# Gathers of the one-head attention spread over look-up, softmax and aggregation, and the softmax taken off the GpSimd queue

**Trace summary.** How to read it: one execution, slowest core, us unless ns; L and a number is a source line. 1 busy time by engine, 2 the same in 40 slices (tenths; PEclk the granted TensorE clock), 3 DMA queues, 4 the chain that set the end, 5 groups by cost and what they waited for, 6 DMA issues and landing times. The chain is left out here.

```text
span 3403.8 us, 58640 instructions
## 1 busy us (share of the span) xinstructions
PE 2157.7 (63%) x11420; PEld 1304.9 (38%) x11420; DVE 2326.7 (68%) x6583; ACT 1463.7 (43%) x5138; POOL 2038.7 (60%) x2210
## 2 busy tenths in 40 slices
PE   3555868767763777638266764577777667267773
PEld 2222545533652333317244332233333356233331
DVE  5763979769697776565477556955555569877656
ACT  2233434420425999853343433300000042399985
POOL 2567777750434777725677773277777634377773
PEclk9766989889886998866599786767677778699977
DMA  2044989875541333417233341033333345033343
GB/s 55 0 151 146 302 260 292 274 233 153 160 142 39 106 106 106 144 44 258 70 105 106 105 144 56 31 104 105 106 105 106 90 137 172 24 106 106 105 141 93
DMA packets 285026, 433.04 MB, mean 127 GB/s; under 512 B 56453, under 2 KB 221252, under 8 KB 284740
## 3 DMA queue, kind: packets, MB, share of 16 engines
q0 software_dynamic: 95232, 261.03, 25.0%
q1 hardware_dynamic: 161736, 146.25, 14.7%
q10 hardware_dynamic: 27772, 22.75, 2.1%
HBM read 345.00 MB, written 84.83 MB: 126 GB/s over the span
## 5 line engine op out<-in xcount | busy, mean ns | idle before, releaser
L1309 POOL DMA_INDIRECT ring<-table,gidx_d x1568 | 1488.7, 949 | 856.0 <-issue 354.3
L1900 PE MATMUL ps<-ring,hot 128*128 x3328 | 1222.0, 489 | 581.7 <-ACT ring L1842 204.7
L1882 DVE TENSOR_TENSOR acc<-acc,ps 128x265 f32 (+2 forms) x1664 | 709.2, 426 | 582.7 <-PE ps L1900 479.0
L1900 PEld LDWEIGHTS ps<-ring,hot 128*128 128x128 f32 x3328 | 644.4, 224 | 1159.0 <-issue 1106.7
L1842 ACT ACTIVATE ring<-ring,edge_aux 128x64 f32<-128x64 f32 (+1 forms) x3528 | 955.8, 353 | 275.0 <-DMA ring<-table,gidx_d 268.9
L872 POOL DMA_INDIRECT sent<-rows,rank_i x416 | 419.5, 1008 | 140.6 <-issue 92.3
L1863 DVE TENSOR_SCALAR hot<-iota,local_d 128x128 f32<-128x128 f32 x1664 | 377.4, 307 | 15.8 <-issue 15.8
L1114 PE MATMUL ps_a<-back,hot_a 128*128 128x256 f32 x1024 | 315.7, 409 | 113.4 <-DVE hot_a L1032 111.8
L1255 ACT ACTIVATE dev<-var 128x25 f32<-128x25 f32 x3 | 0.7, 225 | 697.1 <-DVE var L154 697.1
L1107 PE MATMUL ps_e<-parts,hot_e 128*128 x1176 | 216.2, 303 | 70.5 <-ACT rows L865 48.9
L1043 DVE TENSOR_TENSOR x_sb<-x_sb,ps_a 128x256 f32 x512 | 215.4, 421 | 45.8 <-PE ps_a L1114 34.8
(11 more groups left out here) (300 smaller groups left out, 1641.2 us busy)
## 6 DMA issues: line engine op xcount, KB each, us to landing
back<-sent SPq DMA_DIRECT2D x512, 130.0 KB
ring<-table,gidx_d POOLq DMA_INDIRECT x1568, 2.8
hot_s<-one_hots SPq DMA_DIRECT2D x147, 128.0 KB
hot_d<-one_hots ACTq DMA_DIRECT2D x147, 128.0 KB
low<-low_rows SPq DMA_DIRECT2D x98, 128.0 KB, 5.0
one_hots<-hot SPq DMA_DIRECT2D x98, 128.0 KB
ring<-table SPq DMA_DIRECT2D x3, 3200.0 KB
sent<-rows,rank_i POOLq DMA_INDIRECT x416
```

Source lines behind the costliest of these rows:

```text
L1309: pool.indirect_dma_start(out=ring[:, c % SLOTS, 0:F], out_offset=None, in_=table, in_offset=bass.IndirectOffsetOnAxis(ap=gidx_d[:, c:c + ...
L1882: dve.tensor_tensor(acc[:, bass.ds(t, 1), 0:W], acc[:, bass.ds(t, 1), 0:W], ps[n % B][:, 0:W].unsqueeze(1), ALU.add).then_inc(added, 1)
L1900: nc.tensor.matmul(ps[n % B][:, 0:W], hot[:, b % 2, n % STEP_C, :], ring[:, bass.ds(slots[n % B], 1), 0:W].rearrange("p o w -> p (o w)"), ...
```

**Starting point.**

| what | before |
|---|---|
| median of 3 runs | 3405.94 us |
| the profiled execution, its span | 3405.07 us, 3403.8 us |
| DVE busy | 2326.7 us (68%) |
| PE busy | 2157.7 us (63%) |
| POOL busy | 2038.7 us (60%) |
| ACT busy | 1463.7 us (43%) |
| gathers into the ring (L1309), 1568 of them | 1488.7 us, 949 ns each |
| idle time ahead of the gathers | 856.0 us |
| granted clock of PE, mean | 0.811 |

**Reference program.**

```python
h = (x @ W).reshape(n, heads, -1)
al_s, al_d = einsum(h, a_src), einsum(h, a_dst)          # one value per node and head
e = leaky_relu(al_s[src] + al_d[dst], 0.2)
m = segment_max(e, dst)
ex = exp(e - m[dst])
denom = segment_sum(ex, dst)
out = segment_sum(h[src] * (ex / denom[dst])[:, :, None], dst)
```

**Modification.** For the one-head layer, 45 of the gathers are issued in `look_up`, 12 in `edge_softmax`, and 335 in `aggregate_rows`, where the first 15 need no free slot. The four-head layers keep 72 in `look_up`. POOL does nothing else in the softmax. The 24 terms are now transposed and spread over all chunks by a matmul with a one-hot of the beginnings (`begin_c`), and DVE adds the product to `at_dst`. ACT copies the last column of `edge_aux`, and DVE multiplies the middle ones. SyncE's loop in `look_up` is written out. Code for gathers ahead of the ring's 72 slots (`put_early` and what goes with it in `aggregate_rows`) is there, but with these values of REACH no layer issues any.

```diff
+    PASS = 12
+    REACH = {H: (72, 72), 1: (45, 57)}
...
-        begin_d = sb(top, "begin_d", [1, NT], i32)
+        begin_c = sb(top, "begin_c", [NT - 1, C], fp32)
...
+                        v.step(dve.tensor_scalar(begin_c[:, :], iota_x[0:NB, 0:C], key_col[0:NB, 0:1], -1.0, ALU.subtract, ALU.is_equal))
...
-        def for_begins(engine, body):
-
-            for t0 in range(0, NT - 1, 8):
-                n = min(8, NT - 1 - t0)
-                _, at = nc.values_load_multi_w_load_instructions(
-                    begin_d[0:1, t0:t0 + n], engines=(engine,), min_val=0, max_val=C - 1,
-                    skip_runtime_bounds_check_because="a place in the edge list, shifted")
-                for k in range(n):
-                    body(t0 + k, at[k])
-
-        def gather(pool, ring, table, c):
-            pool.indirect_dma_start(out=ring[:, c % SLOTS, 0:F], out_offset=None, in_=table,
-                                    in_offset=bass.IndirectOffsetOnAxis(ap=gidx_d[:, c:c + 1], axis=0)).then_inc(row_in[c % SLOTS], 16)
-
-        def look_up(nh, at_src, at_dst, beyond, ring, table):
+        gathered = [0] * SLOTS
+        landed = {}
+
+        def gather(pool, ring, table, c, place=None):
+
+            s = c % SLOTS if place is None else place
+            pool.indirect_dma_start(out=ring[:, s, 0:F], out_offset=None, in_=table,
+                                    in_offset=bass.IndirectOffsetOnAxis(ap=gidx_d[:, c:c + 1], axis=0)).then_inc(row_in[s], 16)
+            gathered[s] += 1
+            landed[c] = 16 * gathered[s]
+
+        def early_gathers(pool, ring, table, order, put_out):
+
+            for c in order:
+                k = c - SLOTS
+                if k >= 0:
+                    if k >= PASS:
+                        pool.wait_ge(put_out[k % PASS], 16 * (k // PASS))
+                    gather(pool, ring, table, c, SLOTS - PASS + k % PASS)
+                else:
+                    r = c - (SLOTS - PASS)
+                    if r >= 0 and put_out:
+                        pool.wait_ge(put_out[r], 16 * len(range(r, order_early(H)[1], PASS)))
+                    gather(pool, ring, table, c)
+
+        def order_early(nh):
+
+            n = max(0, REACH[nh][1] - SLOTS)
+            if not n:
+                return list(range(REACH[nh][1])), 0
+            return list(range(SLOTS - PASS)) + list(range(SLOTS, SLOTS + n)) + list(range(SLOTS - PASS, SLOTS)), n
+
+        def put_early(sp, ring, k, put_out):
+            sp.wait_ge(row_in[SLOTS - PASS + k % PASS], landed[SLOTS + k])
+            sp.dma_start(early_rows[k * P:(k + 1) * P, :], ring[:, SLOTS - PASS + k % PASS, 0:F]).then_inc(put_out[k % PASS], 16)
+
+        def look_up(nh, at_src, at_dst, beyond, ring, table, put_out):
...
+                order, n_early = order_early(nh)
+                order = order[:REACH[nh][0]]
+                puts = len([c for c in order if c >= SLOTS])
+                put_at = [36 + k * 6 // 11 for k in range(puts)]
+
+                @block.gpsimd
+                def _(pool):
+                    early_gathers(pool, ring, table, order, put_out)
+
                 @block.sync
                 def _(sp):
-                    with sp.Fori(0, PN // RING) as i:
-                        for r in range(RING):
-                            n = RING * i + r
-
-                            sp.wait_ge(src_product, per_piece * (n + 1))
-                            sp.nop(nofuse=True)
-                            sp.dma_start(hot_s[:, r, :], one_hots[0, bass.ds(n, 1), :, :].rearrange("o p e -> p (o e)")).then_inc(src_in[r], 16)
+                    for n in range(PN):
+                        sp.wait_ge(src_product, per_piece * (n + 1))
+                        sp.dma_start(hot_s[:, n % RING, :], one_hots[0, n, :, :]).then_inc(src_in[n % RING], 16)
+                        for k in range(puts):
+                            if put_at[k] == n:
+                                put_early(sp, ring, k, put_out)
+                    for k in range(puts):
+                        if put_at[k] >= PN:
+                            put_early(sp, ring, k, put_out)
...
-                @block.gpsimd
-                def _(pool):
-                    for c in range(SLOTS):
-                        gather(pool, ring, table, c)
...
+                    for h in range(nh):
+                        last = nc.tensor.transpose(ps[4][0:NT - 1, h * P:(h + 1) * P], beyond[:, :, h], ident[:, :])
+                    last.then_inc(beyond_turned, 1)
+                    pe.wait_ge(beyond_put, 1)
+                    pe.wait_ge(rows_taken, 1)
+                    for h in range(nh):
+                        last = nc.tensor.matmul(ps[h][:, 0:C], beyond_t[:, h * P:(h + 1) * P], begin_c[:, :], start=True, stop=True)
+                    last.then_inc(beyond_spread, 1)
...
+                    dve.sem_inc(rows_taken, 1)
                     runs()
                     dve.sem_inc(ran, 1)
+                    dve.wait_ge(beyond_spread, 1)
+                    for h in range(nh):
+                        v.step(dve.tensor_tensor(at_dst[:, :, h], at_dst[:, :, h], ps[h][:, 0:C], ALU.add))
+                    dve.wait_ge(sv, v.n)
...
-                    dve.wait_ge(dst_added, NT - 1)
...
-                    dve.sem_inc(top_made, 1)
                     dve.wait_ge(copied, 2)
                     v.link(dve.tensor_tensor(d, m, d, ALU.add))
                     v.link(dve.scalar_tensor_tensor(d, d, NEG_SLOPE, d, ALU.mult, ALU.max))
                     v.link(dve.tensor_tensor(s, s, d, ALU.subtract))
                     dve.sem_inc(ready, 1)
+                    v.link(dve.tensor_tensor(edge_aux[:, :, nh:2 * nh], top_src[:, :, 0:nh], is_last[:, :].unsqueeze(2).broadcast_to([P, C, nh]),
+                                             ALU.mult))
                     dve.wait_ge(exped, 1)
-                    dve.wait_ge(aux_made, 2)
+                    dve.wait_ge(aux_made, 1)
 
                 @block.gpsimd
                 def _(pool):
-                    def add_beyond(t, c):
-
-                        if t:
-                            pool.wait_ge(dst_added, t)
-                        pool.tensor_tensor(at_dst[:, bass.ds(c, 1), 0:nh], at_dst[:, bass.ds(c, 1), 0:nh], beyond[:, t:t + 1, :],
-                                           ALU.add).then_inc(dst_added, 1)
-
-                    for_begins(mybir.EngineType.Pool, add_beyond)
-                    pool.tensor_copy(edge_aux[:, :, 2 * nh], is_last[:, :]).then_inc(aux_made, 1)
-                    pool.wait_ge(top_made, 1)
-                    pool.wait_ge(copied, 2)
-                    pool.tensor_tensor(edge_aux[:, :, nh:2 * nh], top_src[:, :, 0:nh], is_last[:, :].unsqueeze(2).broadcast_to([P, C, nh]),
-                                       ALU.mult).then_inc(aux_made, 1)
+                    early_gathers(pool, ring, table, order_early(nh)[0][REACH[nh][0]:], put_out)
+
+                if put_out:
+                    @block.sync
+                    def _(sp):
+                        for k in range(len([c for c in order_early(nh)[0][:REACH[nh][0]] if c >= SLOTS]), order_early(nh)[1]):
+                            put_early(sp, ring, k, put_out)
...
+                    act.wait_ge(beyond_turned, 1)
+                    act.activation(beyond_t[:, 0:nh * P], ps[4][0:NT - 1, 0:nh * P], ACT.Copy).then_inc(beyond_put, 1)
+                    act.activation(edge_aux[:, :, 2 * nh], is_last[:, :], ACT.Copy).then_inc(aux_made, 1)
...
                     for c in range(begun, C):
                         if c >= SLOTS:
-                            pool.wait_ge(freed, c - SLOTS + 1)
+                            pool.wait_ge(freed, c - SLOTS - early + 1)
                         gather(pool, ring, table, c)
...
+            put_out = [sem(scope, f"put_out{r}") for r in range(PASS)] if order_early(nh)[1] else []
             with ExitStack() as rs:
                 with ExitStack() as st:
                     at_src = sb(st, "at_src", [P, C, nh], fp32)
                     at_dst = sb(st, "at_dst", [P, C, nh], fp32)
                     beyond = sb(st, "beyond", [P, NT - 1, nh], fp32)
-                    look_up(nh, at_src, at_dst, beyond, ring, table)
+                    look_up(nh, at_src, at_dst, beyond, ring, table, put_out)
                     edge_aux = sb(rs, "edge_aux", [P, C, 2 * nh + 1], fp32, side="right")
-                    edge_softmax(nh, at_src, at_dst, beyond, edge_aux)
+                    edge_softmax(nh, at_src, at_dst, beyond, edge_aux, ring, table, put_out)
                 acc = sb(rs, "acc", [P, NT, F + 2 * nh + 1], fp32)
-                return aggregate_rows(acc, table, ring, nh=nh, aux=edge_aux, begun=SLOTS, finish=finish)
+                return aggregate_rows(acc, table, ring, nh=nh, aux=edge_aux, begun=REACH[nh][1], finish=finish, put_out=put_out)
```

(44 more changed lines are left out.)

**Outcome.** Run time went down by 0.73%.

The kernel after takes 3380.64 us (median of 4 executions, 3377.87 to 3381.32) against 3405.75 us before (4 executions, 3399.24 to 3408.83): a ratio of 0.9927, with a 95% interval of 0.991 to 0.9944. The forecast was 3390 us; 25.1 us went where 16 were expected.

What follows compares the result with a forecast made beforehand. POOL's gathers were taken to set the one-head layer's time. Gains of 15 us there and 2 in the four-head softmaxes, less 1 for semaphores and set-up, made 16 us: 3390 us, range 3376 to 3398.

Steps and rivals of the forecast that it cites:

- the end moves with the last gather: One-head layer: POOL's gathers, one per 1.25 us, set the time, so the layer ends as its last gather does.
- 45 gathers end the look-up where DVE does: One-head look-up: 45 gathers end at 1615.6, 33.8 us earlier; the softmax begins about 1622.7, where DVE is done too.
- Another boundary: Behind the one-head softmax's 12 gathers: from 1637.8 to 1644, POOL holding the softmax by some 2 us.
- The 320 behind it keep their pace: One-head aggregation: the 320 gathers behind the 73rd run at an unchanged pace.
- The forecast's worry that gathers beneath the softmax slow DVE: One-head softmax: gathers beside it slow DVE, part of the slower case of about 3418 us.
- The four-head softmaxes, 1 us gained in each: Four-head softmaxes: up to 2.8 us back per layer, new DVE additions cost 2 to 3; 1 us gained per layer.
- 1 us given away for semaphores and set-up: Whole kernel: more semaphores and the set-up cost 1 us.
- The strongest way to slower: DVE and consumers slowed, boundaries 15 us each, additions 5 us per softmax: about 3418 us; slower had chance 0.03.

**Why the prediction was right, and which terms of the sum were mis-sized.**

**The main cause.** From its first gather to its last, the one-head layer lasts as long as POOL's 392 gathers, one per 1.25 us, and the pauses among them; what lies ahead of the first and behind the last stayed at about 90 us. Before the change POOL issued 72 gathers in the look-up, which held that block 27 us past DVE's own end, and then none for 29.0 us; a pause of 1.5 us for a free slot followed in the aggregation. After it, 45 gathers end within the look-up, 12 run beneath the softmax, and the pauses are 6.6 and 3.2 us. The pauses fell by 20.8 us, from 30.6 to 9.8, and the layer became 19.9 us shorter (610.9 to 591.0), of 25.1 us in all. Over eight kernels with pauses of 9.8 to 30.6 us, the layer's time less its pauses is 580.0 to 582.5 us. Shown by runs: with all 72 gathers put back into the look-up, and the rest of the change left in, the layer took 610.9 us, as before, and the kernel 3398.2 us against 3404.3; with 45 in the look-up but none in the softmax, look-up and softmax ended as early as in the full change, but the layer was still 607.9 us long, because POOL paused for 25.4 us. With the gathers spread and POOL's additions left in the softmax, it gained 7.7 us.

**That the end moves with the last gather: right.** With 19 gathers beneath the softmax instead of 12, the aggregation began 9.9 us behind DVE's end instead of 0.8, and the layer changed by 0.5 us.

**45 gathers end the look-up where DVE does: right.** The softmax was forecast to begin near 1622.7 and began at 1618.7, 3 us of which the kernel already had in hand at the layer's first gather (1556.7 instead of 1559.7). It began 0.5 us behind DVE's end, as in look-ups whose gathers were long through. The forecast's own sum for the gathers, 1615.6 and a boundary of 6.2, gives 1621.8; its 1622.7 is DVE's end. The last of the 45 gathers ended 6.0 us ahead of the softmax, so the number left almost no reserve.

**"Another boundary" of 6 us behind the softmax: wrong, the term that failed.** The forecast took the 6.2 us behind the look-up's last gather for the price of every block that POOL ends, so that POOL would hold the softmax by 2 us and half of the pause would stay: 14 us left, 15 gained up to the 73rd gather. Measured, that gather came 18.5 us earlier within the layer (118.7 us behind the layer's first before, 100.2 after). The aggregation began 2.6 us behind the last of the 12 gathers and 0.8 us behind DVE; with the same look-up and no gather in the softmax it was 0.5 us behind DVE, so POOL held the block by 0.3 us at most, and not by 2. With 19 gathers, where POOL did end it last, the boundary was 2.9 us; with 57 and 72 gathers in the look-up it was 5.0 and 6.2. One sight of a boundary was no basis for the other. The Trainium skill says in Perfetto Trace Analysis, section "DMA Instruction — SWDGE (GPSIMD)", that such an instruction's recorded end is when the last of its processors has written the descriptors, not when the data has moved. The trace agrees: behind the last of 72, 57 and 19 gathers the DMA engines worked on for 1.4 to 1.5 us. But that is the same in all three, and for another 4.7, 3.4 and 1.3 us behind it the profile shows PE, DVE, ACT, POOL and the DMA engines idle. So the movement of the data is not what makes the boundaries differ. Whether it is the number of gathers or the block that they stand in, and what runs in that time, stays open.

**"The 320 behind it keep their pace": nearly.** From the 73rd gather to the last it was 401.9 us before and 399.9 after. One pause of 1.54 us for a slot, early in the old aggregation, is in this. The forecast's worry that gathers beneath the softmax slow DVE came to 0.3 us: the softmax took 18.9 us with 12 gathers beneath it and 18.6 without.

**The four-head softmaxes, 1 us gained in each: right in mechanism, and in size for the softmax itself.** An addition on DVE fell from 4.60 to 1.79 us once POOL's product was gone; the new additions took 3.13 us, partly in the place of a wait. The two softmaxes, with what lies just around them, gained 0.6 and 1.1 us in the profiles of the two kernels, and 0.9 each on average over eight profiles. At the end of the layers less is seen: the first four-head layer took 590.1 us before and 589.5 after, but also 590.1 and 590.0 in other kernels with the new softmax. The Trainium skill's page SBUF — State Buffer, section "SBUF: two separate sides", says that an operation of DVE with two SBUF inputs and one of GpSimd that reads SBUF lock each other out for the whole instruction. By that rule, if the product has the ports first, the addition stands still for the product's duration and then runs: 2.96 + 1.79 = 4.75 us, beside the 4.60 measured. In the one-head softmax it is 1.01 + 0.57 = 1.58, beside 1.42. The trace agrees to 0.2 us.

**"1 us given away for semaphores and set-up": wrong in sign.** With everything but the spread gathers, the kernel ran 6.1 us under the one before (ratio 0.9978, interval 0.9968 to 0.9987), though its attention layers were the same within 1 us in the profiles. The profiles place it ahead of the first attention layer: the time up to there was 890.3 to 892.0 us in three kernels with the old code and 878.9 to 888.3 in five with the new, 6.4 us less on average. The largest part seen is in the first graph layer, whose 416 scatters cost POOL 419.5 to 421.8 us in the three and 413.8 to 418.6 in the five, 4.6 us less on average. Which line brings that stays open. The kernel before with only the sort's rank tile cut to a quarter, as the change has it, was 3.6 us faster (ratio 0.999, interval 0.9981 to 1.0), which is inconclusive, and its scatters were as long as before, 421.8 us. So 20 of the 25 us are explained by experiments, 1 to 2 by the softmax traces, and 3 to 4 are seen in a stage but not traced to an edit. The forecast came out 9 us too small, and all of its main misses lay on one side: 5 us in the one-head layer, and 4 to 5 in the term for set-up, for whose gain it had no mechanism.

**The strongest way to slower** was that the boundaries grow to 15 us each and the additions cost 5 us per softmax. The two pauses, boundaries included, were 6.6 and 3.2 us, and the additions cost 3.1.

**What to carry to other kernels.**

Where one engine issues a long, steady stream of transfers that ends the stage, count the time in which it issues none, from the first to the last; moving work in front of it matters only by how that sum changes. A head start that is too long can itself hold a block: give each block as many transfers as it has time for, and free the issuing engine from small work in between. Cut each trace at a few fixed points before comparing totals: here identical code ahead of the first attention layer differed by 9 us between two executions, more than several of the effects.

**What the runs showed of the hardware that was not expected.**

- Between the last recorded gather and the next block's first work lay 6.2 us with 72 gathers in the block (in three kernels), 5.0 with 57, and 2.9 with 19 in another block. The gathers' data were through 1.4 to 1.5 us behind the record each time; in the rest the profile shows no busy engine and no DMA.
- Three of the 12 gathers beneath the softmax were longer, 1.31, 1.47 and 1.07 us instead of 0.95, and the same three (the 7th, 9th and 11th) in both traces in which gathers ran beneath it from its start. From the first's start to the last's end the 12 took 15.7 us, and 14.8 in the kernel where they ran behind POOL's additions.
- POOL's additions of 128x1 took 0.19 us, and 0.92 to 0.95 where DVE's scans ran beside them.
